# Two attention layers on one core: a new opening, transfers issued by step, maxima by one SBUF-to-SBUF transfer, and projections in smaller pieces

## The chip, the cores and the metric

The kernel runs on one core of one Trainium2 chip. The core has TensorE (matmuls, results in PSUM), VectorE, ScalarE, GpSimd (POOL in the profile) and SyncE (SP), which here only issues transfers; each engine works through its own list in order and waits on semaphores. The metric is the device time of one execution in microseconds (us); lower is better. Before the change it is 1560.88 us, the median of three runs (1560.4 to 1565.4).

## The reference

Two residual attention layers over x of shape (16, 256, 512): 16 batches, 256 channels, 512 positions. The same 0/1 mask of shape (16, 512) serves both. The first layer has 8 heads of 32 channels, one projection that is query, key and value at once, and an output projection; the second has 16 heads of 16 channels and three projections.

```python
def _L0_cond_ref(x, mask, Wq, Wo):
    xt = jnp.transpose(x, (0, 2, 1))
    q = xt @ Wq.T
    qh = q.reshape(B, T, NH, dk).transpose(0, 2, 1, 3)
    scores = scale * jnp.einsum('bhqd,bhkd->bhqk', qh, qh)
    logits = (scores * cmask + (1.0 - cmask) * NEG) * rmask
    attn = jax.nn.softmax(logits, axis=-1)
    ctx = jnp.einsum('bhqk,bhkd->bhqd', attn, qh)
    ...
    out = ctx @ Wo.T
def _L1_cond_ref(x, mask, Wq, Wk, Wv, b):
    ...
    Q, K, V = (proj(Wq), proj(Wk), proj(Wv))
    att = jnp.einsum('bhqd,bhkd->bhqk', Q, K) * (1.0 / math.sqrt(Dh))
    att = att + b[0]
    att = att * m + (1.0 - m) * NEG_INF
    att = jax.nn.softmax(att, axis=-1)
    y = jnp.einsum('bhqk,bhkd->bhqd', att, V)
x = x + _L0_cond_ref(x, cond_2048, L0_cond_Wq, L0_cond_Wo)
x = x + _L1_cond_ref(x, cond_2048, L1_cond_Wq, L1_cond_Wk, L1_cond_Wv, L1_cond_b)
```

## The kernel before

The work is cut into 32 batches: m = 0 to 15 are the first layer's, 16 to 31 the second's. A batch has groups of four heads, two in the first layer and four in the second, 96 groups in all. A group has eight steps, so there are 768 steps t; s is the step within a batch. A step handles two heads and one block of 128 positions.

Every step has two score products. S (`scores`, L776) gives queries by keys; VectorE takes the row maxima from it (`reduce`, L639). T (`scores_t`, L793) gives keys by queries with the maxima already subtracted; ScalarE takes exp of it (`exponent`, L554). The maxima get into T as extra rows of `q_tile`: the 128 rows hold the query in a high and a low part (32-row blocks for the products of parts), and spare rows hold mask terms ("edges") and the maxima. `split_max` makes a high and a low part of a group's maxima and transposes them into `max_t`; `store_max` (L567) writes them to DRAM, `load_max` (L575 and L581) reads them back as rows of `q_tile`. Both are issued by ScalarE: the store at step 3 of the group before, the load at step 6.

S runs AHEAD = 14 steps before T. S and T share three PSUM buffers `pair` in turn, so a product waits until the buffer's tenant of three products earlier has been read: the second S of a pair of steps waits for the exp of the pair's first T, and a T waits for a reduction of an S two steps earlier.

`attend` (L809) multiplies exp's results with the values every second step. In the first layer the sums of exp are made by GpSimd and VectorE (`add_first` L431, `add_next` L659) and by `total` (L820, L822); in the second they come out of `attend`. They go to `sums_flat` by a transfer (`spread_sums`), are inverted by VectorE (`invert`, L665), go to DRAM and come back spread over the partitions (`store_inv`, `load_inv`), and GpSimd scales the context.

Projections of later batches (`unit`, L753; the first layer's transposes of the values L739) stand between the steps where `units_at` puts them, by the tables UNITS0 and UNITS1. They share one PSUM bank, `misc`, with `total`. In the second layer a unit of six matmuls stands as two pieces of three after the even steps. O is the first layer's output projection; VectorE adds the residual to it (`add_resid`, L670). GpSimd splits x and the projections into high and low parts (`split_x` L394 and L396, `low_q0`, `split1`).

SyncE's list sets the transfers. For each group it holds a whole half of the next operands (`stack_half`, L256 to L264: six pieces of 256 KB and the edges), then the residual's load, then the sums, then `store_inv` and `load_inv`. In the second layer the stack goes with groups 0 and 1 of a batch.

In the opening GpSimd fills `q_tile` and VectorE `k_tile` with zeros, the first three batches are projected, then 14 S steps run, and then the loop of T begins.

Of the kernel before, what the change touches and what calls it, by code (L numbers as in the profile page):

```python
# [5 lines left out]
F32 = mybir.dt.float32  # L6
# [9 lines left out]
AHEAD = 14  # L16


def build(nc, x, mask, wq0_t, wo0_t, wq1_t, wk1_t, wv1_t, bias, ident_in, out):
# [40 lines left out]
    def max_loads(gg):  # L60
        return 16 * (gg + 1) if gg < 2 * B else 16 * (2 * B + 2 * (gg + 1 - 2 * B))

    stack_need = {}
    stack_total = {(h, p): 0 for h in range(2) for p in range(2)}
    for m in range(M):
        for half in range(2):
            stack_total[half, m % 2] += 16 * (8 if m < B else 10)
            stack_need[m, half] = stack_total[half, m % 2]

# [8 lines left out]
    UNITS0 = {0: (("V", 0, 2),), 4: (("V", 1, 2),), 6: (("Q", 0, 3),), 8: (("Q", 1, 3),),  # L78
              12: (("O", 0, -1),), 14: (("O", 1, -1),)}
    UNITS1 = {4: ("V", 0, 1), 8: ("V", 1, 1), 16: ("Q", 0, 2), 20: ("Q", 1, 2), 24: ("K", 0, 2), 28: ("K", 1, 2)}  # L80

    def units_at(m, s):
# [4 lines left out]
        elif m == B - 3:  # L87
            table = {0: ("V", 0, B - 1), 4: ("V", 1, B - 1), 6: ("Q", 0, B), 8: ("Q", 1, B),
# [3 lines left out]
        elif m == B - 2:  # L92
            table = {0: ("K", 0, B), 4: ("K", 1, B), 6: ("V", 0, B), 8: ("V", 1, B),
# [3 lines left out]
        elif m == B - 1:  # L97
            table = {0: ("Q", 0, B + 1), 4: ("Q", 1, B + 1), 6: ("K", 0, B + 1), 8: ("K", 1, B + 1),
# [3 lines left out]
        else:  # L102
            for first in (s, s - 2):
                if first in UNITS1:
                    kind, half, ahead = UNITS1[first]
                    if m + ahead < M:
                        yield kind, half, m + ahead, (s - first) // 2, 2
# [10 lines left out]
    with ExitStack() as ctx:  # L118
# [10 lines left out]
        q_edges = dram("q_edges", (2, B, 4, T))  # L129
        k_edges = dram("k_edges", (2, B, 4, T))  # L130
        max_rows = dram("max_rows", (6 * B, P, 32))
# [40 lines left out]
        mrow_lo = [k_edge_sb[0][:, 1], k_edge_sb[1][:, 1]]  # L172
# [11 lines left out]
        tiles_set = sem("tiles_set")  # L184
        ident_loaded = sem("ident_loaded")
# [19 lines left out]
        max_stored = sem("max_stored")  # L205
# [23 lines left out]
        def _(sp):  # L229
# [13 lines left out]
            def stack_half(m, half):  # L243
                par = m % 2
                loaded = stack_loaded[half, par]
                hs = slice(4 * half, 4 * half + 4)
                if m >= 2:
                    sp.wait_ge(t_full, step0(m - 2) + 4 * groups(m - 2) * (half + 1))
# [63 lines left out]
            for r in range(2):  # L312
                sp.dma_start(q_edge_sb[0][:, r], mask).then_inc(keep_loaded, 16)
# [560 lines left out]
```

## Time and profile before

| what | us |
|---|---|
| median of three runs | 1560.88 |
| the profiled execution | 1566.32 |
| its span, first to last instruction | 1564.5 |
| TensorE matmuls busy | 1397.0 |
| VectorE busy | 1137.0 |
| ScalarE busy | 956.5 |
| GpSimd busy | 751.5 |

The profile is one execution. Its own time is 5.4 us over the median, and 1.8 us of it lie outside the span. Busy shares are means over stages of different limits: matmuls are pipelined, so a busy TensorE is not one at its peak. Idle time of an engine counts only where another waits for it.

### The profile page before, as it was taken

How to read it: one execution, taken by the hardware profiler on the slowest of the kernel's cores; microseconds unless marked ns; L12 is line 12 of the kernel's file. 1: busy time of each engine (PE TensorE's matmuls, PEld its weight loads, DVE VectorE, ACT ScalarE, POOL GpSimd, SP SyncE). 2: the span in 40 equal slices, each digit the busy share in tenths (PEclk: the TensorE clock that was granted, in tenths of full speed). 3: DMA queues.
4: the chain of work that ended last, by engine and by line, in shares of the span. 5: the costliest groups of instructions: out<-in, count | busy, mean ns of one | idle time of the engine just before them, and what ended most of it. 6: DMA issues, size and time to landing. Idle time of an engine off the chain costs nothing.

```text
span 1564.5 us, 22690 instructions
## 1 busy us (share of the span) xinstructions
PE 1397.0 (89%) x7872; PEld 609.8 (39%) x7872; DVE 1137.0 (73%) x1265; ACT 956.5 (61%) x1089; POOL 751.5 (48%) x524
## 2 busy tenths in 40 slices
PE   3799999999999999989989989988999899899874
PEld 2454444444444445433333333333333333333321
DVE  5687767777777777768777777767887777777781
ACT  2265556555555554546667667666776667677664
POOL 7555555555666564524344434534443543445212
PEclk9999999999999999989999999999999999999898
DMA  6334445555554544343443344344334433433402
GB/s 188 126 115 147 148 148 159 156 156 161 163 151 150 148 147 122 114 131 94 130 118 108 115 132 129 96 125 132 109 116 145 130 103 123 127 96 101 138 25 70
DMA packets 157298, 199.03 MB, mean 127 GB/s; under 512 B 62496, under 2 KB 63904, under 8 KB 157120
## 3 DMA queue, kind: packets, MB, share of 16 engines
q1 hardware_dynamic: 130752, 194.43, 40.6%
q10 hardware_dynamic: 26432, 3.15, 1.4%
q8 instruction: 63, 1.03, 0.3%
q14 instruction: 51, 0.42, 0.1%
HBM read 76.42 MB, written 19.66 MB: 61 GB/s over the span
## 4 chain that ended last, share of the span: by engine, by line
PE 56%; DMA 15%; DVE 9%; ACT 7%; issue 5%; SPq 4%; POOL 1%; ACTq 0%; POOLq 0%; DVEq 0%
PE ctx_bank L809 16%; PE pair L793 16%; PE misc L753 11%; PE pair L776 10%; DMA q_tile<-max_rows 8%; ACT probs L554 6%; DVE row_max L639 4%; DMA resid<-in_x 4%; DVE acc_y L659 4%; SPq L256 2%; PE misc L820 1%; DMA inv_rows<-inv_flat 1%; PE misc L822 1%; ACT v L524 1%; DMA inv_sum<-inv_rows 1%
## 5 line engine op out<-in xcount | busy, mean ns | idle before, releaser
L639 DVE TENSOR_REDUCE row_max<-pair 128x2 f32<-128x1024 f32 x768 | 928.0, 1217 | 272.6 <-PE pair L776 269.1
L554 ACT ACTIVATE probs<-pair 128x1024 f32<-128x1024 f32 x768 | 783.2, 1026 | 540.2 <-PE pair L793 513.5
L793 PE MATMUL pair<-q_tile,k_tile 64*128 64x512 f32 (+1 forms) x1536 | 444.3, 480 | 53.1 <-DMA q_tile<-max_rows 34.8
L776 PE MATMUL pair<-k_tile,q_tile 64*128 64x512 f32 (+1 forms) x1536 | 380.5, 414 | 52.6 <-ACT probs L554 47.4
L809 PE MATMUL ctx_bank<-probs,v 128*32 128x512 f32 x3072 | 416.1, 614 | 4.9 <-ACT ctx_sb L563 3.1
L793 PEld LDWEIGHTS pair<-q_tile,k_tile 64*128 64x128 f32 (+1 forms) x1536 | 179.0, 188 | 492.3 <-issue 293.8
L442 POOL TENSOR_TENSOR ctx_sb<-ctx_sb,inv_sum 128x512 f32<-128x512 f32 x64 | 81.9, 1280 | 422.0 <-DMA inv_sum<-inv_rows 414.7
L776 PEld LDWEIGHTS pair<-k_tile,q_tile 64*128 64x128 f32 (+1 forms) x1536 | 195.4, 191 | 117.4 <-ACT probs L554 80.7
L431 POOL TENSOR_TENSOR acc_y<-probs 128x1024 f32<-128x1024 f32 x64 | 151.2, 2385 | 13.1 <-ACT probs L554 11.4
L440 POOL TENSOR_TENSOR context<-ctx_sb,inv_sum 128x512 f32<-128x512 f32 x32 | 41.1, 1285 | 215.8 <-issue 107.3
L809 PEld LDWEIGHTS ctx_bank<-probs,v 128*32 128x32 f32 x3072 | 61.4, 108 | 138.6 <-issue 131.9
L445 POOL TENSOR_TENSOR acc_y<-ctx_sb,acc_y 128x512 f32<-128x512 f32 x64 | 81.8, 1278 | 66.4 <-DMA acc_y<-x_scratch 59.3
L659 DVE TENSOR_TENSOR acc_y<-acc_y,probs 128x1024 f32<-128x1024 f32 x64 | 102.7, 1605 | 2.9 <-POOL acc_y L431 2.9
L665 DVE RECIPROCAL inv_flat<-sums_flat 128x16 f32<-128x16 f32 x96 | 23.7, 247 | 85.6 <-DMA sums_flat<-ctx_sb 81.7
L753 PE MATMUL misc<-x_hi,w_hi_q 128*128 128x512 f32 x128 | 61.2, 478 | 23.6 <-POOL x_lo L396 21.0
L396 POOL TENSOR_TENSOR x_lo<-x_tile,x_hi 128x1024 fp32r<-128x1024 f32 x32 | 75.9, 2371 | 2.6
L403 POOL TENSOR_TENSOR raw_k<-raw_q,mask_b 128x512 f32<-128x512 f32 x32 | 42.5, 1328 | 65.8 <-issue 49.8
L753 PE MATMUL misc<-context,w_o 128*128 128x512 f32 x128 | 61.4, 602 | 3.5 <-DVE resid L670 1.7
L513 ACT ACTIVATE raw_q<-misc 128x512 f32<-128x512 f32 x64 | 37.9, 592 | 34.6 <-PE misc L753 34.6
L563 ACT ACTIVATE ctx_sb<-ctx_bank 128x512 f32<-128x512 f32 x96 | 56.8, 591 | 1.2 <-PE ctx_bank L809 1.2
L753 PE MATMUL misc<-x_lo,w_hi_q 128*128 128x512 f32 x128 | 54.1, 423 | 0.0
L753 PE MATMUL misc<-x_hi,w_lo_q 128*128 128x512 f32 x128 | 54.0, 422 | 0.0
(64 smaller groups left out, 1036.7 us busy)
## 6 DMA issues: line engine op xcount, KB each, us to landing
q_tile<-hi_q SPq DMA_DIRECT2D x96, 256.0 KB
k_tile<-hi_k SPq DMA_DIRECT2D x96, 256.0 KB
inv_sum<-inv_rows SPq DMA_DIRECT2D x96, 256.0 KB
q_tile<-lo_q SPq DMA_DIRECT2D x48, 256.0 KB
k_tile<-lo_k SPq DMA_DIRECT2D x48, 256.0 KB
x_tile<-in_x SPq DMA_DIRECT2D x16, 512.0 KB, 5.4
mask_b<-in_mask SPq DMA_DIRECT2D x32, 256.0 KB, 5.9
k_tile<-hi_q SPq DMA_DIRECT2D x32, 256.0 KB
```

What stands on the lines that cost most here:

```text
L396: pool.tensor_tensor(x_lo[:, :], x_tile[:, :], x_hi[:, :].bitcast(F32), ALU.subtract).then_inc(x_split, 1)
L431: pool.tensor_tensor(acc[:, 2 * p:2 * p + 2], probs[:, t % RING], probs[:, (t + 2) % RING], ALU.add).then_inc(acc_first, 1)
L442: pool.tensor_tensor(ctx_sb[:, gg % 2], ctx_sb[:, gg % 2], inv_sum[:, :], ALU.mult).then_inc(normed, 1)
L445: pool.tensor_tensor(y_tile[:, g], ctx_sb[:, gg % 2], y_tile[:, g], ALU.add).then_inc(added, 1)
L554: act.activation(probs[:, t % RING], pair[t_tenancy(t) % 3][:, :], ACT.Exp, scale=SCALE[layer(m)]).then_inc(exp_done, 1)
L563: act.activation(ctx_sb[:, gg % 2], ctx_bank[:, :], ACT.Copy).then_inc(ctx_read, 1)
L639: dve.tensor_reduce(dst, pair[s_tenancy(t) % 3][:, :], AX.X, ALU.max).then_inc(reduce_done, 1)
L659: dve.tensor_tensor(acc[:, 2 * p:2 * p + 2], acc[:, 2 * p:2 * p + 2], probs[:, t % RING], ALU.add).then_inc(acc_next, 1)
L753: done = pe.matmul(o, lhs_t, rhs, start=start, stop=stop)
L776: done = pe.matmul(bank[:, j], q_tile[rows, par, slot, c * P:(c + 1) * P], k_tile[rows, par, slot], start=True, stop=True)
L793: done = pe.matmul(bank[:, j], k_tile[rows, par, slot, c * P:(c + 1) * P], q_tile[rows, par, slot], start=True, stop=True)
L809: done = pe.matmul(ctx_bank[32 * j:32 * j + 32, :], lhs_t, probs[:, (2 * u + j // 2) % RING, j % 2], start=c == 0, stop=c == KC - 1)
```

## The change

The lead of S over T becomes 16 steps, two whole groups. `split_max` then ends a step before the group's end; the maxima are transposed in four blocks of 32x32 into one of two buffers of 32 partitions, and one transfer from SBUF to SBUF takes them to `q_tile`, issued by ScalarE at step 1 of the group before they are used. The extra rows are numbered differently, so that one transfer suffices.

SyncE waits for named steps (`step_reached`) and issues the stack's pieces between them, in the second layer over groups 0, 1 and 2. The sums are sent after two steps of a group (first layer) or three (second), the residual is asked for in the batch's first group.

In the first layer V moves from step 0 to 2 and `total` from step 2 to 1 of a group. In the second, from batch 17 on, Q's halves and K's first are in three pieces of two matmuls, and units stand after 15 of the 16 even steps of a batch.

In the opening ScalarE fills half of each tile and VectorE a quarter of the whole; VectorE masks the first batch's projection straight from PSUM; only batch 0 is projected before S begins, and the units of batches 1 and 2 stand between the S steps.

```diff
-AHEAD = 14
+AHEAD = 16
...
-    UNITS1 = {4: ("V", 0, 1), 8: ("V", 1, 1), 16: ("Q", 0, 2), 20: ("Q", 1, 2), 24: ("K", 0, 2), 28: ("K", 1, 2)}
+    UNITS1 = {0: ("V", 0, 1, 2), 4: ("V", 1, 1, 2), 10: ("Q", 0, 2, 3), 16: ("Q", 1, 2, 3), 22: ("K", 0, 2, 3), 28: ("K", 1, 2, 2)}
...
             for m in range(M):
...
+            for gg in range(6 * B):
+                m, g = batch_of(gg)
...
+                if m < B:
+                    stack = (m + 1, 1) if g == 0 else (m + 2, 0)
+                    step_reached(0)
+                    if stack[0] <= B or g == 0:
+                        stack_half(*stack, 0, 2)
+                    if g == 0 and m >= 2:
+                        store_x1(m - 2)
+                    step_reached(2)
+                    if gg >= 1:
+                        spread_sums(gg - 1)
...
+                    step_reached(4)
...
+                    if g == 0 and m >= 1:
+                        load_resid(m - 1)
...
+                    step_reached(5)
+                    if stack[0] <= B or g == 0:
+                        stack_half(*stack, 5, 8)
...
+                    step_reached(3)
+                    spread_sums(gg - 1)
...
-                act.wait_ge(max_stored, 16 * (gg + 1))
...
+                act.wait_ge(max_t_done, gg + 1)
+                if gg > 0:
+                    act.wait_ge(t_full, 8 * gg - 7)
+                dst = q_tile[63:P:64, par, 4 * g:4 * g + 4] if m < B else q_tile[31:P:32, par, 2 * g:2 * g + 2]
+                act.dma_start(dst.bitcast(F32), max_t[:, gg % 2]).then_inc(max_loaded, 16)
...
-                    if s % 8 == 6 and gg + 1 < 6 * B:
+                    if s % 8 == 1 and gg + 1 < 6 * B:
                         load_max(gg + 1)
...
-                dve.transpose(max_t[:, :], max_split[:, :]).then_inc(max_t_done, 1)
+                if gg > 1:
+                    dve.wait_ge(max_loaded, 16 * (gg - 1))
+                for b in range(4):
+                    done = dve.transpose(max_t[:, gg % 2, 32 * b:32 * b + 32], max_split[32 * b:32 * b + 32, :])
+                done.then_inc(max_t_done, 1)
...
+            start_units = {2: ("Q", 0, 1), 4: ("Q", 1, 1), 5: ("V", 0, 1), 7: ("V", 1, 1), 11: ("Q", 0, 2), 13: ("Q", 1, 2)}
             for t in range(AHEAD):
                 scores(t)
+                if t in start_units:
+                    unit(*start_units[t], 0, 1)
```

How the order moves, first on TensorE in the second layer: two pairs of steps with the pieces of Q's projection, before.

```order
L793 MATMUL pair1<-q_tile,k_tile 128x512 x2
L776 MATMUL pair2<-k_tile,q_tile 128x512 x2
L753 MATMUL misc<-x_hi,w_hi_q1 128x512
L753 MATMUL misc<-x_lo,w_hi_q1 128x512
L753 MATMUL misc<-x_hi,w_lo_q1 128x512
L793 MATMUL pair0<-q_tile,k_tile 128x512 x2
L776 MATMUL pair1<-k_tile,q_tile 128x512 x2
```

And after; T is L867 there, S L850, a projection L827, the context product L883.

```order
L867 MATMUL pair0<-q_tile,k_tile 128x512 x2
L850 MATMUL pair1<-k_tile,q_tile 128x512 x2
L827 MATMUL misc<-x_hi,w_hi_q1 128x512
L827 MATMUL misc<-x_lo,w_hi_q1 128x512
L867 MATMUL pair2<-q_tile,k_tile 128x512 x2
L850 MATMUL pair0<-k_tile,q_tile 128x512 x2
L883 MATMUL ctx_bank<-probs,v1 32x512 x4
L867 MATMUL pair1<-q_tile,k_tile 128x512 x2
L850 MATMUL pair2<-k_tile,q_tile 128x512 x2
L827 MATMUL misc<-x_hi,w_lo_q1 128x512
L827 MATMUL misc<-x_hi,w_hi_q1 128x512
```

Two matmuls instead of three stand between the S of a pair's first step and the T of its second.

On ScalarE, from one load of maxima to the next in the second layer, before (L554 is exp, L563 the read of the context):

```order
L581 DMA q_tile<-max_rows 2x32x32 x2
L554 ACTIVATE probs<-pair 128x1024 x4
L563 ACTIVATE ctx_sb<-ctx_bank 128x512
L554 ACTIVATE probs<-pair 128x1024
L567 DMA max_rows<-max_t 128x32
L554 ACTIVATE probs<-pair 128x1024 x3
```

The same stretch after (L614 is exp, L623 the read of the context):

```order
L632 DMA q_tile<-max_t 4x8x128
L614 ACTIVATE probs<-pair 128x1024
L623 ACTIVATE ctx_sb<-ctx_bank 128x512
L614 ACTIVATE probs<-pair 128x1024 x7
```

The store is gone, and the load stands one exp before the read of the context instead of four.

On SyncE, the first group of a second-layer batch, before:

```order
L256 DMA q_tile<-hi_q 32x4x512
L256 DMA q_tile<-lo_q 32x4x512
L256 DMA q_tile<-hi_q 32x4x512
L256 DMA k_tile<-hi_k 32x4x512 x2
L256 DMA k_tile<-lo_k 32x4x512
L263 DMA q_tile<-q_edges 4x4x512
L264 DMA k_tile<-k_edges 4x4x512
L263 DMA q_tile<-q_edges 4x4x512
L264 DMA k_tile<-k_edges 4x4x512
L275 DMA sums_flat<-ctx_sb 128x1x16
L279 DMA inv_rows<-inv_flat 128x16
L285 DMA inv_sum<-inv_rows 128x1x512
```

And after:

```order
L264 DMA q_tile<-hi_q 32x4x512
L264 DMA q_tile<-lo_q 32x4x512
L286 DMA sums_flat<-ctx_sb 128x1x16
L264 DMA q_tile<-hi_q 32x4x512
L264 DMA k_tile<-hi_k 32x4x512 x2
L248 DMA mask_b<-in_mask 128x512
L264 DMA k_tile<-lo_k 32x4x512
L271 DMA q_tile<-q_edges 8x4x512
L271 DMA k_tile<-k_edges 8x4x512
L290 DMA inv_rows<-inv_flat 128x16
L296 DMA inv_sum<-inv_rows 128x1x512
```

The sums' transfer stood behind ten transfers of the stack and stands behind two.

## Rows read from the trace of the kernel before

**Rows 1.** The page's part 4: the chain that ended last, share of the span by line.

```profile
PE ctx_bank L809 16%; PE pair L793 16%; PE misc L753 11%; PE pair L776 10%; DMA q_tile<-max_rows 8%; ACT probs L554 6%; DVE row_max L639 4%; DMA resid<-in_x 4%; DVE acc_y L659 4%; SPq L256 2%; PE misc L820 1%; DMA inv_rows<-inv_flat 1%; PE misc L822 1%; ACT v L524 1%; DMA inv_sum<-inv_rows 1%
```

**Rows 2.** Timeline, ScalarE: start, us, engine, line, operation, out<-in, count; then idle before.

```profile
68.10 1.02 ACT L554 ACTIVATE probs<-pair 128x1024 f32<-128x1024 f32 x1 [15.05 <-PE pair L793]
...
674.63 1.02 ACT L554 ACTIVATE probs<-pair 128x1024 f32<-128x1024 f32 x1 [1.46 <-PE pair L793]
...
737.27 1.94 ACT L554 ACTIVATE probs<-pair 128x1024 f32<-128x1024 f32 x2 [0.18 <-PE pair L793]
...
1445.39 1.94 ACT L554 ACTIVATE probs<-pair 128x1024 f32<-128x1024 f32 x2 [0.20 <-PE pair L793]
```

**Rows 3.** Timeline of a second-layer stretch: T is L793, S is L776.

```profile
1081.51 0.50 PE L793 MATMUL pair<-q_tile,k_tile 64*128 64x512 f32 x2
...
1084.73 0.50 PE L793 MATMUL pair<-q_tile,k_tile 64*128 64x512 f32 x2
...
1086.39 0.50 PE L793 MATMUL pair<-q_tile,k_tile 64*128 64x512 f32 x2
...
1088.00 0.19 PEld L776 LDWEIGHTS pair<-k_tile,q_tile 64*128 64x128 f32 x2 [1.03 <-ACT probs L554]
...
1089.43 0.50 PE L793 MATMUL pair<-q_tile,k_tile 64*128 64x512 f32 x2
...
1095.50 0.40 PE L753 MATMUL misc<-x_lo,w_hi_q 128*128 128x512 f32 x1
...
1095.74 0.40 PE L753 MATMUL misc<-x_hi,w_lo_q 128*128 128x512 f32 x1
```

**Rows 4.** The same timeline at a group's boundary.

```profile
1090.91 1.27 ACTq L581 DMA_DIRECT2D q_tile<-max_rows  x2
...
1094.49 0.19 PEld L793 LDWEIGHTS pair<-q_tile,k_tile 64*128 64x128 f32 x2 [2.86 <-DMA q_tile<-max_rows]
```

**Rows 5.** Waits of the second layer, 700 to 1540 us: us in total, times, longest.

```profile
PE pair L793 <- DMA q_tile<-max_rows: 34.3, 35, 3.0
...
DVE inv_flat L665 <- DMA sums_flat<-ctx_sb: 68.5, 37, 7.4
```

**Rows 6.** Timeline, TensorE: T of steps 0 and 1, then 4 and 5, of a first-layer batch.

```profile
401.12 0.70 PE L793 MATMUL pair<-q_tile,k_tile 128*128 128x512 f32 x2
...
404.00 0.74 PE L793 MATMUL pair<-q_tile,k_tile 128*128 128x512 f32 x2 [0.47 <-DVE row_max L639]
...
411.46 0.72 PE L793 MATMUL pair<-q_tile,k_tile 128*128 128x512 f32 x2
...
412.84 0.71 PE L793 MATMUL pair<-q_tile,k_tile 128*128 128x512 f32 x2
```

**Rows 7.** Timeline of the tail: the last sums' transfer and its reciprocal.

```profile
1549.11 0.55 SPq L275 DMA_DIRECT2D sums_flat<-ctx_sb  x1
...
1551.03 0.25 DVE L665 RECIPROCAL inv_flat<-sums_flat 128x16 f32<-128x16 f32 x1 [6.63 <-DMA sums_flat<-ctx_sb]
```

**Rows 8.** Groups by line and form: busy us, mean ns of one | idle before.

```profile
L639 DVE TENSOR_REDUCE row_max<-pair 128x2 f32<-128x1024 f32 x768 | 928.0, 1217 | 272.6 <-PE pair L776 269.1
...
L431 POOL TENSOR_TENSOR acc_y<-probs 128x1024 f32<-128x1024 f32 x64 | 151.2, 2385 | 13.1 <-ACT probs L554 11.4 <-PE misc L822 1.6
...
L659 DVE TENSOR_TENSOR acc_y<-acc_y,probs 128x1024 f32<-128x1024 f32 x64 | 102.7, 1605 | 2.9 <-POOL acc_y L431 2.9
...
L653 DVE STREAM_TRANSPOSE max_t<-max_split 128x32 f32<-128x32 f32 x96 | 20.3, 211 | 3.5 <-DVE max_split L649 0.3
...
L670 DVE TENSOR_TENSOR resid<-misc,resid 128x512 f32<-128x512 f32 x32 | 21.1, 660 | 40.3 <-DMA resid<-in_x 38.2 <-PE misc L753 2.1
```

**Rows 9.** Timeline of the opening.

```profile
2.47 6.92 POOL L448 MEMSET q_tile<- 128x8192 f32 x1
...
13.45 0.76 PE L753 MATMUL misc<-x_hi,w_hi_q 128*128 128x512 f32 x1 [13.45 <-POOL x_lo L396]
...
50.13 3.11 PE L776 MATMUL pair<-k_tile,q_tile 128*128 128x512 f32 x8
```

**Rows 10.** DMA issues: count, KB each, median us from issue to landing.

```profile
resid<-in_x SPq DMA_DIRECT2D x16, 512.0 KB, 6.4
```

More of the change, by code:

```diff
@@ L102, in units_at @@
         else:
[L103 to L107, printed above, removed]
+            table = UNITS1 if m > B else UNITS1_FIRST
+            for first in (s, s - 2, s - 4):
+                if first in table:
+                    kind, half, ahead, pieces = table[first]
+                    if m + ahead < M and s - first < 2 * pieces:
+                        yield kind, half, m + ahead, (s - first) // 2, pieces
             if m == B and s in (12, 14):
@@ L241, in load_mask, with stack_part @@
                 sp.dma_start(mask_b[:, :], mask[m % B].unsqueeze(0).broadcast_to([P, T])).then_inc(mask_loaded, 16)
-            def stack_half(m, half):
+            def stack_part(m, half, i):
                 par = m % 2
-                loaded = stack_loaded[half, par]
                 hs = slice(4 * half, 4 * half + 4)
-                if m >= 2:
+                if i == 0 and m >= 2:
                     sp.wait_ge(t_full, step0(m - 2) + 4 * groups(m - 2) * (half + 1))
-                for tile, kind, order in ((q_tile, "Q", ("hi", "lo", "hi")), (k_tile, "Q" if m < B else "K", ("hi", "hi", "lo"))):
+                if i < 6:
+                    tile, kind, blk, part = stack_parts(m)[i]
@@ new lines, in stack_part @@
+                    src = (hi if part == "hi" else lo)[part_buffer(kind, m)]
+                    dst = (q_tile if tile == "q" else k_tile)[blk:P:4, par, hs].rearrange("p s t -> p (s t)")
+                    sp.dma_start(dst.bitcast(F32), src[:, half].bitcast(F32)).then_inc(stack_loaded[half, par], 16)
+                else:
+                    tile, edges = (q_tile, q_edges) if i == 6 else (k_tile, k_edges)
+                    if m < B:
+                        dst, src, rows = tile[31:P:32, par, hs], edges[0][m], 4
+                    else:
+                        dst, src, rows = tile[15:P:16, par, hs], edges[1][m - B], 8
+                    sp.dma_start(dst.bitcast(F32), src.unsqueeze(1).broadcast_to([rows, 4, T])).then_inc(stack_loaded[half, par], 16)
@@ L266, in spread_sums, with stack_half @@
+            def stack_half(m, half, first=0, last=8):
+                for i in range(first, last):
+                    stack_part(m, half, i)
             def spread_sums(gg):
```

313 lines of the change are left out of this document (171 added, 142 removed).

## The prediction

> **What bounds the kernel now.** I read the chain of waits first. By line it is mostly TensorE (context products, the two score products, projections), and the largest item that is no engine is the transfer that puts the row maxima into q_tile, 7.6% of the span [rows 1]. So TensorE's own order sets the end, interrupted by waits. Next I read exp's rows at the start of some batches [rows 2], which cut the span into stages: opening 68.1 us; the first layer's 16 batches from 68.10 to 674.63, 606.5 us or 37.9 each; batch 16, 62.6 us; batches 17 to 29 from 737.27 to 1445.39, 708.1 us or 54.5 each; batches 30 and 31 with the tail, 119.1 us to the span's end at 1564.5 (the small table).
>
> Then the pace inside a second-layer batch. A pair of steps with a projection piece of three matmuls lasts from 1081.51 to 1084.73, 3.22 us, and TensorE has no wait in it. A pair without a piece lasts 3.04 us (1086.39 to 1089.43), nearly as long, because the second S waits 1.03 us for exp [rows 3]. A batch of 12 pairs with a piece and 4 without would take 12 x 3.22 + 4 x 3.04 = 50.8 us; it takes 54.5. The 3.7 us over it stand at the group boundaries: the maxima are asked for at 1090.91 and the first T of the next group starts at 1094.49, its weight load having waited 2.86 us [rows 4]. In the second layer TensorE is charged 34.3 us for that transfer in 35 waits, and VectorE 68.5 us for the sums [rows 5], which then come late because their transfer stands behind the whole stack on SyncE's queue.
>
> In the first layer the trace has a different culprit: VectorE waits 38.2 us for the residual's load, by the row of the residual's addition [rows 8]. The step in which that is felt is step 0: 401.12 to 404.00, 2.88 us, with 0.47 us of it a wait for the reductions, against 1.38 us for the same work at step 4 (411.46 to 412.84) [rows 6].
>
> **The change part by part.**
>
> *Maxima.* With the lead at 16 steps, the reductions of a group end at step 7 of the group before the one that they used to end in step 1 of; store and load become one transfer issued at step 1 and needed at step 8. A small SBUF-to-SBUF transfer is in the trace: the sums leave at 1549.11 and the reciprocal starts at 1551.03, 1.9 us [rows 7]. Seven steps of some 1.55 us are 10.9 us, so the wait goes whole. Alone this is 34.3 us less TensorE idleness in the second layer.
>
> *Sums.* They are sent after three steps of the group instead of behind eight or ten stack transfers, and are needed at step 6: three steps, 4.6 us, against 1.9 us. VectorE's wait goes. It partly ran beside the wait for the maxima, so I do not add 68.5 us; both are in the 3.7 us a batch.
>
> *Pieces in the second layer.* Q of both halves and K of the first are cut in three pieces of two matmuls, laid on nine pairs; six pairs keep three matmuls (V, and K's second half); one pair is empty. A matmul of a piece takes 0.24 us (1095.50 to 1095.74 [rows 3]), so a piece of two makes a pair of 3.22 - 0.24 = 2.98; I take 3.00, since exp must be done by then and is only just. A batch: 6 x 3.22 + 9 x 3.00 + 3.04 = 49.4 us. What is late next is VectorE: its reciprocal (step 6) and the splitting of the maxima (step 7) now stand side by side, and one transpose of 0.21 us becomes four [rows 8]. No row shows a 32x32 transpose; it costs between nothing and 0.21 us more for each of three, and I take 0.2 us of stall a group, 0.8 a batch. So 50.2 us against 54.5: batches 17 to 29 give 13 x 4.3 = 56 us. Ends: 28 us (only the 34.3 us of charged waits, 13 of 16 batches), 66 us (49.4 reached).
>
> *Batches 30 and 31.* Almost no pieces there, so the waits at eight boundaries are what can go: at 0.9 us each, a quarter of 3.7, 7 us, and I take 3 more for the slower matmuls behind such a wait. Together 10 us (4 to 13). The tail after the last exp is not touched.
>
> *Batch 16* keeps its pieces, has two O units and the last first-layer sums besides, and took 8 us more than the next ones. I take 6 us: 3.7 at its four boundaries and a little over 2 of the rest (0 to 9).
>
> *First layer.* The residual is asked for half a batch earlier, V moves from step 0 to 2 and the sums from step 2 to 1. By the steps above, step 0 loses 1.5 us, and steps 1 and 15, which I suppose the same backlog stretches, 0.3 each: 2.1 us a batch. Against it VectorE's work thickens at steps 13 to 15: three reductions at 1.22, two additions at 1.61, two residual additions at 0.66 [rows 8], and the reciprocal and the split, now there too, which I estimate at 1.4 from their short forms (the transpose takes 0.21, now up to four times), come to 9.6 us, in TensorE's 7.1 (three steps of 37.9/16). A reduction ends some 2.4 us into its step and its buffer is wanted two steps on, at 4.7, so 2.3 us of the 2.5 are covered; I let 0.4 us stay. I take 1.7 us for the 15 batches after the first, and 2 us more for the last two, which are slowed by further POOL work: 27 us. Ends: 10 us lost (the paced stack pieces make a first S wait now and then), 40 won.
>
> One rule of the Trainium skill speaks against this term. Row first: the additions L659 average 1605 ns and POOL's L431 2385 ns, and a reduction over as many columns is 1217 [rows 8]. The Trainium skill's "SBUF — State Buffer", section "SBUF: two separate sides", says that a VectorE operation with two SBUF inputs and a GpSimd operation that reads SBUF exclude each other, and whichever comes later blocks until the other has ended. The surplus of some 0.4 us in the mean of 1605 agrees in direction. By that rule an addition at the thickened end of a batch could cost up to a whole POOL operation, not 0.4 us; this is a rival below.
>
> *Opening.* POOL's fill of 6.92 us goes to ScalarE and VectorE, so the first projection, now at 13.45, can start about 5 us earlier. Now three batches are projected before the first S, from 13.45 to 50.13, 12.2 us each [rows 9]; then 14 reductions run, and the first exp is at 68.10 [rows 2]. After it one batch comes before the first S: 8.4 + 12.2, and 1.5 for the masking that now passes through VectorE, make 22 us. Sixteen reductions at 1.22 and two splits end at 43 us if the other two batches' units hide behind them; laid end to end, those add 15 us. I take 50: 18 us, ends 10 and 25.
>
> Sum: 18 + 27 + 6 + 56 + 10 = 117 us from a profiled execution of 1566.3 (span 1564.5): 1449. That execution was 5.4 us above the median of the runs, so I forecast 1444.
>
> **Rivals.**
>
> *Pieces of two bring nothing* (0.12). The second S of a pair still finds exp unfinished, and pairs cost 3.2. For it: in the empty pair the wait is 1.03 us, and two matmuls with their gap fill little more than half of that. Against: the empty pair would then be no faster either, and it is 3.04. It costs 9 x 0.2 = 1.8 us in 13 batches, 23 us: 1467.
>
> *VectorE becomes the bound of the second layer* (0.10). Its work in a batch is 32 x 1.22 + 4 x 1.4 = 44.6 us of 50, and reciprocal and split are adjacent. If every group loses 0.9 us instead of 0.2 there, 0.7 x 4 x 14 = 39 us: 1483. Against: the same two-step slack, here 3.1 - 2.1 = 1.0 us.
>
> *The shared port takes the first layer's gain* (0.07). Each of the two additions at a batch's end stands behind a whole POOL addition of 2.39 us, not its mean share of 0.4: 4 us more, so TensorE is 4.4 us late where 2.1 were won. The 15 batches then lose 2.3 where the sum wins 1.7, 60 us: 1504; with one addition of the two blocked, half of it: 1474. Against: POOL's additions of a group are asked for at steps 3 and 4 and 2 x 2.39 us later, at step 5 or 6, they are over.
>
> *The paced stack comes late* (0.05; the other side). The last three transfers of each half now leave after step 5 and the first S that needs them is at step 8 in the first layer; the edges are among them. Issue takes 2 us, and the residual's load shows 6.4 us from issue to landing [rows 10]: 8.4 us against three steps of 2.3, so TensorE would wait at each half. From 1.9 us at each of 62 halves the 117 us are gone and the kernel is slower; at 2.5 us it takes 1444 + 155 = 1599. Against: the residual has twice the bytes of a stack piece and sixteen times those of the edges, and the second layer gives ten steps instead of three.
>
> **How the numbers follow.** The forecast case, 1444, has 0.66 and its own range 1424 to 1464; the rivals 0.12, 0.10, 0.07, 0.05. The range for all is 1412 to 1490: below it the far ends of the terms together, above it the far end of the shared port, late pieces, and two rivals at once. 0.3%, 4.7 us, is what a measurement of this kernel can tell from none. Faster 0.95; the late pieces reach the other side in part of their 0.05: same 0.02, slower 0.03.
>
> **What would show it.** Right: no wait of T for the maxima's transfer; the first exp near 50 us; 15 of 16 pairs of a second-layer batch at 3.0 or 3.2 us and the batch at 50; VectorE without waits for sums or residual; first-layer step 0 without a wait. Wrong: T or S waiting for the reductions at steps 0 and 1 of each group; S waiting for q_tile or k_tile transfers at a group's start; pairs with two matmuls at 3.2; the first exp after 58.

## The result and the profile after

The changed kernel takes 1502.1 us (median of 4 runs, 1499.1 to 1507.7) against 1562.1 before: a ratio of 0.962, 95% interval 0.958 to 0.965. It is faster by 60 us, half of the 117 us forecast. The profiled execution took 1504.5 us (span 1502.7), so it is 55 us above the 1449 of my sum. The page's busy line, then the chain by line of its part 4, answer to [rows 1]:

```profile
PE 1384.3 (92%) x7872; PEld 607.5 (40%) x7872; DVE 1235.6 (82%) x1555; ACT 966.0 (64%) x1092; POOL 744.1 (50%) x522
...
PE pair L867 18%; PE ctx_bank L883 16%; PE misc L827 14%; PE pair L850 12%; DVE row_max L719 9%; ACT probs L614 3%; DVE max_split L727 3%; DMA sums_flat<-ctx_sb 2%; PE misc L894 2%; DVE max_t L734 2%; DVE acc_y L741 2%; PE misc L896 2%; DVE max_split L729 2%; PE misc L813 1%; ACT raw_q L573 1%
```

The transfer of the maxima, 8% of the chain before, is gone from it. What came in its place is VectorE: the reductions L719 doubled to 9%, and the split of the maxima (cast L727, transposes L734) is on the chain for the first time. The start rows of exp cut the span as in [rows 2] (first exp, batch 16, batch 17, batch 30):

```profile
46.56 1.01 ACT L614 ACTIVATE probs<-pair 128x1024 f32<-128x1024 f32 x1
...
637.73 1.02 ACT L614 ACTIVATE probs<-pair 128x1024 f32<-128x1024 f32 x1 [0.84 <-PE pair L867]
...
701.86 1.03 ACT L614 ACTIVATE probs<-pair 128x1024 f32<-128x1024 f32 x1
...
1393.08 1.03 ACT L614 ACTIVATE probs<-pair 128x1024 f32<-128x1024 f32 x1
```

| us | before | forecast | after | missed |
|---|---|---|---|---|
| opening, to the first exp | 68.1 | 50 | 46.6 | -3.4 |
| first layer, 16 batches | 606.5 | 579.5 | 591.2 | 11.7 |
| batch 16 | 62.6 | 56.6 | 64.1 | 7.5 |
| batches 17 to 29 | 708.1 | 652.1 | 691.2 | 39.1 |
| batches 30, 31 and tail | 119.1 | 109.1 | 109.6 | 0.5 |

The miss is in the 13 steady batches of the second layer: 53.2 us each instead of 50.2. These are waits of the changed kernel from 660 to 1480 us, by engine and line (us in total, times, longest), against [rows 5]:

```profile
PEld pair L867 <- DVE row_max L719: 103.8, 104, 2.1
...
PE pair L867 <- DVE row_max L719: 29.4, 41, 1.2
...
DVE inv_flat L747 <- DMA sums_flat<-ctx_sb: 10.7, 6, 6.3
```

No T waits for the maxima any more, and VectorE's wait for the sums fell from 68.5 to 10.7 us. T's weight load now waits 103.8 us for the reductions, against this row of the kernel before (700 to 1540 us):

```profile
PEld pair L793 <- DVE row_max L639: 37.2, 45, 1.7
```

What such a wait costs is read from the length of the steps, because some of these waits belong to the normal pace of a pair. Where T is late is seen in one batch. This is the timeline of the changed kernel at step 7, where the reductions of a group end (T is L867, S is L850):

```profile
871.65 1.23 DVE L719 TENSOR_REDUCE row_max<-pair 128x2 f32<-128x1024 f32 x1
872.23 2.38 POOL L452 TENSOR_TENSOR x_lo<-x_tile,x_hi 128x1024 fp32r<-128x1024 f32 x1
...
872.91 1.72 DVE L727 CAST max_split<-row_max 128x16 fp32r<-128x16 f32 x1
...
874.67 0.18 DVE L729 TENSOR_TENSOR max_split<-row_max,max_split 128x16 fp32r<-128x16 f32 x1
874.88 0.84 DVE L734 STREAM_TRANSPOSE max_t<-max_split 32x32 f32<-32x32 f32 x4
875.66 3.43 DVE L719 TENSOR_REDUCE row_max<-pair 128x2 f32<-128x1024 f32 x3
...
876.89 0.50 PE L867 MATMUL pair<-q_tile,k_tile 64*128 64x512 f32 x2 [1.24 <-DVE row_max L719]
```

The cast of 16 elements a partition takes 1.72 us and ends at 874.63, 20 ns after GpSimd's x_lo (874.61). Elsewhere the same cast takes 0.17. The split thus does not end a step before the group's end, as the section on the change has it: it starts 0.4 us after T of step 8 (872.54) and ends in step 9. The next reductions stand behind it, the buffer of S is free late, and T of step 10, the last row, starts after 1.24 us of waiting. At step 31 it is the subtraction, beside GpSimd's masking of K; the last row is T of step 2 of the next batch:

```profile
859.40 0.17 DVE L727 CAST max_split<-row_max 128x16 fp32r<-128x16 f32 x1
859.50 1.28 POOL L474 TENSOR_TENSOR raw_k<-raw_k,mask_b 128x512 f32<-128x512 f32 x1 [1.26 <-ACT raw_k L579]
859.61 1.20 DVE L729 TENSOR_TENSOR max_split<-row_max,max_split 128x16 fp32r<-128x16 f32 x1
...
862.85 0.50 PE L867 MATMUL pair<-q_tile,k_tile 64*128 64x512 f32 x2 [0.53 <-DVE row_max L719]
```

By position in a batch, over the 13 batches: the split at step 7 has the cast at 1.72 us each time, that at 31 the subtraction at 1.20, that at 23 a cast of 0.53 in the mean (0.17 to 1.27), and that at 15 a subtraction of 0.46. The median pairs right after them take 4.35, 3.82, 3.46 and 3.10 us, where undisturbed ones take 3.04 (8, 9), 3.22 (0, 1), 3.05 (24, 25) and 3.05 (16, 17): lost are 1.3, 0.6, 0.4 and 0.05 us. After step 23 not all of it is the split: in three of the 13 batches the reciprocal at step 22 waited 0.5 to 1.2 us for the sums. These are the groups of the whole execution (busy us, mean ns, idle before), against L653 of [rows 8]:

```profile
L734 DVE STREAM_TRANSPOSE max_t<-max_split 32x32 f32<-32x32 f32 x384 | 76.9, 200 | 7.4 <-DVE max_split L729 0.3
...
L727 DVE CAST max_split<-row_max 128x16 fp32r<-128x16 f32 x96 | 61.3, 639 | 3.3
L729 DVE TENSOR_TENSOR max_split<-row_max,max_split 128x16 fp32r<-128x16 f32 x96 | 36.0, 375 | 3.3
```

VectorE thus has 57 us more of transposes and 54 us more of casts and subtractions. Two theories follow. A: the short operations stand behind a whole GpSimd operation, and that is what T pays. B: VectorE simply works more at a group's end, the transposes above all. C is my old rival: pairs with two matmuls bring nothing.

In three of the 13 batches a further 2.7 us follow at steps 9 to 12. These windows of one of them (start:end, length, busy of PE, PEld, DVE, ACT, POOL, granted clock, DMA) show what goes with it:

```profile
1030.00:1036.00 6.00, 4.11 (x29) 1.43 (x21) 5.69 (x9) 3.20 (x5) 2.40 (x2) 0.88 0.47 115
1036.00:1042.00 6.00, 6.00 (x22) 2.02 (x22) 3.12 (x3) 3.15 (x4) 2.55 (x2) 0.55 0.25 84
```

TensorE idled 1.9 us in the first window, and the granted clock then fell to 0.55, near the lower of its two levels (1.2 GHz). In the ten other batches the same stall was followed by a clock of 1.00, and no run here shows what sets the three apart.

### The profile page after: what moved, and what is told of

It is laid out like the page before. It is cut to its first block, busy times and chain, and to the rows that moved or that the text cites. A ratio compares the mean times of both kernels' runs of the same rounds, so it can differ in the third digit from the quotient of the medians.

```text
span 1502.7 us, 22966 instructions
## 1 busy us (share of the span) xinstructions
PE 1384.3 (92%) x7872; PEld 607.5 (40%) x7872; DVE 1235.6 (82%) x1555; ACT 966.0 (64%) x1092; POOL 744.1 (50%) x522
## 4 chain that ended last, share of the span: by engine, by line
PE 65%; DVE 18%; issue 8%; ACT 4%; DMA 3%; ACTq 1%; POOL 0%; SPq 0%; POOLq 0%; DVEq 0%
PE pair L867 18%; PE ctx_bank L883 16%; PE misc L827 14%; PE pair L850 12%; DVE row_max L719 9%; ACT probs L614 3%; DVE max_split L727 3%; DMA sums_flat<-ctx_sb 2%; PE misc L894 2%; DVE max_t L734 2%; DVE acc_y L741 2%; PE misc L896 2%; DVE max_split L729 2%; PE misc L813 1%; ACT raw_q L573 1%
## 5 line engine op out<-in xcount | busy, mean ns | idle before, releaser
L719 DVE TENSOR_REDUCE row_max<-pair 128x2 f32<-128x1024 f32 x768 | 916.7, 1211 | 190.3 <-PE pair L850 184.4
L614 ACT ACTIVATE probs<-pair 128x1024 f32<-128x1024 f32 x768 | 783.6, 1026 | 427.0 <-PE pair L867 416.9
L867 PE MATMUL pair<-q_tile,k_tile 64*128 64x512 f32 (+1 forms) x1536 | 443.6, 480 | 42.5 <-DVE row_max L719 42.1
L883 PE MATMUL ctx_bank<-probs,v 128*32 128x512 f32 x3072 | 412.3, 608 | 7.8 <-ACT ctx_sb L623 3.2
L850 PE MATMUL pair<-k_tile,q_tile 64*128 64x512 f32 (+1 forms) x1536 | 381.3, 415 | 28.1 <-ACT probs L614 23.5
L867 PEld LDWEIGHTS pair<-q_tile,k_tile 64*128 64x128 f32 (+1 forms) x1536 | 178.7, 186 | 466.9 <-issue 308.3
L850 PEld LDWEIGHTS pair<-k_tile,q_tile 64*128 64x128 f32 (+1 forms) x1536 | 191.1, 189 | 92.9 <-ACT probs L614 50.9
L883 PEld LDWEIGHTS ctx_bank<-probs,v 128*32 128x32 f32 x3072 | 61.9, 108 | 132.7 <-issue 125.3
L741 DVE TENSOR_TENSOR acc_y<-acc_y,probs 128x1024 f32<-128x1024 f32 x64 | 101.5, 1586 | 0.5
L734 DVE STREAM_TRANSPOSE max_t<-max_split 32x32 f32<-32x32 f32 x384 | 76.9, 200 | 7.4 <-DVE max_split L729 0.3
L827 PE MATMUL misc<-context,w_o 128*128 128x512 f32 x128 | 62.4, 610 | 5.1 <-POOL context L496 5.1
L827 PE MATMUL misc<-x_hi,w_hi_q 128*128 128x512 f32 x128 | 56.3, 440 | 10.8 <-DVE w_lo_q L689 8.7
L727 DVE CAST max_split<-row_max 128x16 fp32r<-128x16 f32 x96 | 61.3, 639 | 3.3
L638 ACT ACTIVATE sums_sb<-misc 128x512 f32<-128x512 f32 x32 | 19.1, 598 | 68.3 <-PE misc L896 68.3
L450 POOL CAST x_hi<-x_tile 128x1024 fp32r<-128x1024 f32 x32 | 42.8, 1338 | 37.0 <-PE misc L827 35.4
L623 ACT ACTIVATE ctx_sb<-ctx_bank 128x512 f32<-128x512 f32 x96 | 56.9, 593 | 1.2 <-PE ctx_bank L883 1.2
```

What stands on the lines that cost most here:

```text
L614: act.activation(probs[:, t % RING], pair[t_tenancy(t) % 3][:, :], ACT.Exp, scale=SCALE[layer(m)]).then_inc(exp_done, 1)
L719: dve.tensor_reduce(dst, pair[s_tenancy(t) % 3][:, :], AX.X, ALU.max).then_inc(reduce_done, 1)
L727: dve.tensor_copy(parts[:, 0].bitcast(F32R), src).then_inc(max_hi_done, 1)
L734: done = dve.transpose(max_t[:, gg % 2, 32 * b:32 * b + 32], max_split[32 * b:32 * b + 32, :])
L741: dve.tensor_tensor(acc[:, 2 * p:2 * p + 2], acc[:, 2 * p:2 * p + 2], probs[:, t % RING], ALU.add).then_inc(acc_next, 1)
L827: done = pe.matmul(o, lhs_t, rhs, start=start, stop=stop)
```

## The experiments

**GpSimd waits for the split, second layer.** GpSimd alone is changed:

```diff
+ after_split = {7: 3, 16: 4, 22: 5, 31: 6}
+ if m > B and s in after_split:
+     pool.wait_ge(max_split_done, group0(m) + after_split[s])
```

> The changed kernel with one edit: in batches 17 to 29 GpSimd waits, before four of its operations (the splitting of x at step 7, Q's halves at 16 and 22, K's second half at 31), until VectorE has done the cast and the subtraction of the maxima of the group whose reductions end just there. VectorE's own work is unchanged, to the instruction. Theory A (VectorE's 16-element cast and subtraction stand behind a whole GpSimd operation, and the reductions that follow make S and T late): the cast at step 7 falls from 1.72 to about 0.18 us, the subtraction at step 31 from 1.20 to 0.18, the pairs at steps 0, 8 and 24 lose 0.6, 1.3 and 0.4 us, so 13 x 2.3 = 30 us: 1472 (1465 to 1485), batches 17 to 29 at 50.9. Theory B (VectorE simply has more work there: four transposes of 0.84 us beside the reciprocal): nothing changes, 1500 to 1506, or it is slower where x_lo comes late for Q's first piece. Theory C (pairs with two matmuls are no faster): no change either.

Measured: 1484.1 us, ratio 0.951 (0.946 to 0.955). 18 of the 30 us came. Its timeline at step 7 (T is L870, the split L730 to L737):

```profile
815.01 0.17 DVE L730 CAST max_split<-row_max 128x16 fp32r<-128x16 f32 x1
...
815.22 0.17 DVE L732 TENSOR_TENSOR max_split<-row_max,max_split 128x16 fp32r<-128x16 f32 x1
815.42 0.84 DVE L737 STREAM_TRANSPOSE max_t<-max_split 32x32 f32<-32x32 f32 x4
815.46 1.04 POOL L450 CAST x_hi<-x_tile 128x1024 fp32r<-128x1024 f32 x1 [4.41 <-DVE max_split L732]
...
816.57 2.37 POOL L452 TENSOR_TENSOR x_lo<-x_tile,x_hi 128x1024 fp32r<-128x1024 f32 x1
817.68 0.19 PEld L870 LDWEIGHTS pair<-q_tile,k_tile 64*128 64x128 f32 x2 [0.84 <-DVE row_max L722]
...
819.08 0.47 PE L830 MATMUL misc<-x_hi,w_hi_q 128*128 128x512 f32 x1 [0.67 <-POOL x_lo L452]
```

The cast is back at 0.17 us, T of step 10 (817.68) starts 3.05 us after T of step 8, the normal pace of a pair, and the median pairs after steps 7 and 31 are 3.04 and 3.22: the losses of 1.3 and 0.6 us are gone, without a change of VectorE's program. B falls. Two new losses hold the rest: the last row's 0.67 us, in which Q's first piece waits for the later x_lo (13 times, 8.7 us), and steps 24 and 25, now 3.9 us in the median and 4.2 in the mean. There the reciprocal waited up to 3.6 us (in 11 of the 13 batches 0.4 us or more) for sums that SyncE sends right behind y's 512 KB:

```profile
833.56 0.62 SPq L313 DMA_DIRECT2D acc_y<-x_scratch  x1
834.28 0.58 SPq L286 DMA_DIRECT2D sums_flat<-ctx_sb  x1
...
841.63 0.25 DVE L750 RECIPROCAL inv_flat<-sums_flat 128x16 f32<-128x16 f32 x1 [2.89 <-DMA sums_flat<-ctx_sb]
```

**The same in the first layer too.**

```diff
  if s == 15:
+     pool.wait_ge(max_split_done, group0(m) + 4)
      split_x(m + 4)
```

> As the run before, and in the first layer too GpSimd starts the splitting of x at step 15 only after VectorE has split the maxima that are due there. In the changed kernel the cast at that place takes 1.5 us, behind x_lo of 2.37 us, and the next batch's step 0 starts with T waiting 1.09 us for the reductions. Theory A: that wait goes in some 13 batches, 13 us more than the run before: 1459 (1450 to 1472). Theory B: no change against 1502. Mixed: if only the second layer is decided by the port, it equals the run before.

Measured: 1486.1 us, ratio 0.952 (0.947 to 0.956): no gain over the run before. In the changed kernel the place looks as the second layer's (the cast beside x_lo, then T of steps 1 and 2):

```profile
339.08 2.37 POOL L452 TENSOR_TENSOR x_lo<-x_tile,x_hi 128x1024 fp32r<-128x1024 f32 x1
339.97 1.51 DVE L727 CAST max_split<-row_max 128x16 fp32r<-128x16 f32 x1
339.99 0.30 PEld L867 LDWEIGHTS pair<-q_tile,k_tile 128*128 128x128 f32 x2 [1.09 <-DVE row_max L719]
...
343.83 0.30 PEld L867 LDWEIGHTS pair<-q_tile,k_tile 128*128 128x128 f32 x2 [0.84 <-DVE row_max L719]
```

With the gate this cast falls from 1.51 to 0.17 us in the median, but step 1, into which it runs, stays at 3.84 us: the cast cost T nothing here. Step 0 falls from 1.84 to 1.46 us, 0.4 us a batch or some 5 us, too few for these times, and half of it is there in the run before too (1.65), which has no gate in the first layer. I had read the wait of 1.09 us as the cast's. But it ends at 339.99, when the cast has only just begun: it was for a reduction ahead of it. What is shorter ahead of that reduction is the first of the two additions L741 at the batch's end, beside GpSimd's low part of Q: 2.18 us in the changed kernel, 1.79 with the gate, in the median. The expectation of 13 us was wrong.

**The old pieces.** `table = UNITS1_FIRST` in all second-layer batches, x split at step 11, Q at 20 and 24.

> The changed kernel with the second layer's projections laid as before (pieces of three matmuls in 12 pairs, x split at step 11, Q at 20 and 24); opening, maxima, sums and stack stay changed. Theory A: the pieces of two are worth 9 x 0.22 = 2.0 us a batch, 26 us, but with them came the collision at step 7 (1.3 us a batch, 17 us), so 1502 + 26 - 17 = 1511 (1503 to 1520). Theory B: the loss at the group ends stays and the 26 us go: 1528. Theory C (pieces of two bring nothing): 1485 to 1502.

Measured: 1504.3 us, ratio 0.963 (0.958 to 0.968), 2 us from the changed kernel: inside A's range, but too near C's 1502 to tell the two apart. The steps decide. The split at step 7 takes 1.26 us again (no x_lo beside it), and the pair after it 3.23, what three matmuls take without a loss; it was 4.35. Pairs with three matmuls are 3.22 where those with two were 3.05 or, where ScalarE also reads the context, 3.20. So pieces of two do work in six of their nine pairs, and the collision that came with their earlier x took it back: batches 17 to 29 take 686.0 us here and 691.2 in the changed kernel, so as made the new pieces won nothing.

**O later in batch 16.** O at steps 14 and 15 instead of 12 and 14.

> The changed kernel with the last two output projections of the first layer in batch 16 at steps 14 and 15 instead of 12 and 14. Theory: at step 12 TensorE waits 5.1 us for the last scaled context, whose inverse sums are asked for only at 656.16 us behind six stack pieces on SyncE's queue, and the matmuls behind that wait run slowly; from step 14 on nothing waits. Batch 16 falls from 64.1 to 56 to 58 us and the time by 6 to 8 us: 1495. Rival: O's two halves, now in neighbouring steps, wait for VectorE's addition between them, or batch 16 is long because of its first-layer sums and the slow clock: 0 to -2 us, 1500 to 1502.

Measured: 1500.4 us, ratio 0.961 (0.957 to 0.965); batch 16 62.7 instead of 64.1. The time is the rival's, but not for its reasons. In the changed kernel the last first-layer context (POOL) comes so late that O's half (PE L827) waits 5 us:

```profile
656.16 0.55 SPq L296 DMA_DIRECT2D inv_sum<-inv_rows  x1
...
662.53 1.26 POOL L496 TENSOR_TENSOR context<-ctx_sb,inv_sum 128x512 f32<-128x512 f32 x1 [17.06 <-issue]
...
663.94 3.75 PE L827 MATMUL misc<-context,w_o 128*128 128x512 f32 x4 [5.12 <-POOL context L496]
```

Moved, O still waits 1.7 us, but steps 12 to 15 take 10.9 us instead of 16.2, 5.3 us less where 6 to 8 were expected. Steps 24 to 27 take 11.2 us instead of 7.8 and give most of it back. They took 9.9 and 10.1 in the second run and with the old pieces, where O stands as in the change, so that this loss comes from moving O is not shown. And in the eight runs with O as in the change and the new pieces batch 16 took 61.6 to 65.3 us: one execution can't tell 62.7 from 64.1.

**The gates, and the two new losses mended.** On the second run: Q's and K's pieces with x_lo come last, and y is asked for after the sums.

```diff
+ if pieces == 3:
+     terms = [(c, x_hi, w) for c in range(C) for w in (w_hi[w0], w_lo[w0])] + [(c, x_lo, w_hi[w0]) for c in range(C)]
...
- if g == 2:
-     load_y(m - B)
  step_reached(3)
  spread_sums(gg - 1)
...
  elif g == 2:
+     load_y(m - B)
```

> The gates of the run before last (GpSimd waits for the split of the maxima, in both layers), and two edits for what they laid bare. There step 10 lasts 2.04 us instead of 1.40, because Q's first piece waits for x_lo, which now ends later: the pieces with x_lo are put last, so that only the third piece waits. And steps 24 and 25 last 3.9 us instead of 3.05 in the median and up to 6, because VectorE's reciprocal waits up to 6 us for sums that are sent behind y's 512 KB: y is now asked for after the sums. Theory A: batches 17 to 29 come to about 50.1 us, 25 us less in 13 batches: 1460 (1453 to 1468). Rival: the collision is only moved (GpSimd's later operations meet other VectorE work), and the time stays at 1475 to 1486.

Measured: 1477.3 us (1471.1 to 1481.2), ratio 0.944 (0.940 to 0.949). In the profiled execution six of the 13 batches take 50.2 to 50.3 us, with all pairs near 3.04 to 3.23: there the forecast's 50.2 is reached. The seven others lose 0.5 to 4 us at steps 0, 24 and 25, so the median is 50.8 and the mean 51.1. Of the 42 us expected against 1502, 25 came. (This run and the next three ran on another chip, where the kernel before takes 1566.2 us, the last two on a third, 1562.0: across chips the ratios compare better than the times.) The 6 us of the expectation were a misreading: in the two gated runs waits of the reciprocal of over 4 us stand in batch 31 alone.

**Four more transposes** in each split, into a spare tile; everything else as in the run before.

> The run before with four more transposes of 0.21 us in every split of the maxima, into a spare tile that nothing reads. In the changed kernel a split (cast, subtraction, transposes) of 1.5 us costs TensorE nothing, one of 2.2 us 0.6 us and one of 2.7 us 1.3 us, so some 1.45 us are covered. A (only what goes beyond that cover is paid): the split grows from 1.25 to 2.1 us and costs 0.6 us in each of 62 second-layer groups, 37 us. B (every us that VectorE works more at a group's end is paid): 0.84 x 62 = 52 us, and 13 us in the first layer: 65. If VectorE's load doesn't matter without a collision: 0 to 10 us.

Measured: 1511.9 us, ratio 0.966 (0.962 to 0.970): 34.6 us more than the run before on the same chip. The four pairs after a split, those that begin with steps 0, 8, 16 and 24, take 3.66, 3.65, 3.66 and 3.66 us instead of 3.22, 3.04, 3.05 and 3.05: three are 0.61 us longer, as A said, and the first, whose projection made it 0.18 longer already, 0.44. One of them, at step 8 (T of step 8 stands at 935.36, of step 10 in the last row):

```profile
935.73 0.17 DVE L731 CAST max_split<-row_max 128x16 fp32r<-128x16 f32 x1
...
936.15 0.84 DVE L738 STREAM_TRANSPOSE max_t_spare<-max_split 32x32 f32<-32x32 f32 x4
...
937.01 0.84 DVE L740 STREAM_TRANSPOSE max_t<-max_split 32x32 f32<-32x32 f32 x4
...
939.01 0.50 PE L881 MATMUL pair<-q_tile,k_tile 64*128 64x512 f32 x2 [0.54 <-DVE row_max L723]
```

This gives the cover: the split grew from 1.26 to 2.12 us, and what goes beyond 1.5 us is paid.

**The first layer's second sums at step 10.** `s == (10 if m < B and gg % 2 else 1)` for TensorE's sums and ScalarE's read of them.

> The changed kernel with the first layer's second sums of a batch at step 10, where they stood before, instead of step 9; the first stay at step 1. Steps 8 to 11 took 9.50 us before and take 9.97 now: the sums now follow a projection of six matmuls in the step before, 4.2 us pass without a T, ScalarE has nothing left to do, and the next pair waits for exp. If that is the cause, 0.47 us come back in 15 batches: 7 us, 1495. Rival: the stretch is longer because VectorE or SyncE are late there; then nothing changes, 1500 to 1504.

Measured: 1494.1 us, ratio 0.955 (0.951 to 0.959). Steps 8 to 11 take 9.50 instead of 9.97 us in the median, the first layer 584.1 instead of 591.2 (588.8 to 594.5 in the seven other runs that neither moved its sums nor added transposes). That the place of the sums is the cause is shown by moving them back; the way to it, through a ScalarE with nothing to do, is argued.

**Everything together,** with the two O units late and the inverse sums of batch 16 asked for earlier.

> Everything together: gates, order of the pieces, y after the sums, the first layer's sums at step 10, and in batch 16 the two O units at steps 14 and 15 with the inverse sums asked for earlier (sums sent after step 2, reciprocal at step 4, its store and load before the last stack pieces). If the parts add up: 1460 less 7 for the sums and 6 for batch 16, 1447 (1438 to 1458), which is what was forecast for the change. Rival: the parts overlap, and it is no faster than the gates with the two edits, 1460.

Measured: 1464.1 us (1459.5 to 1469.4), ratio 0.936 (0.932 to 0.940): the best version, 38 us below the changed kernel (which ran on another chip), though not the 1447 expected. In its profiled execution (span 1457.7) the first layer takes 580.1 (forecast 579.5), batch 16 60.1 (56.6), batches 17 to 29 662.7 (652.1), 50.8 each in the median where 50.26 is what the median pairs add up to. One batch shows what is left: the same collision with another partner, y's addition, whose data came late (the last row is T of step 26):

```profile
1232.03 1.28 POOL L504 TENSOR_TENSOR acc_y<-ctx_sb,acc_y 128x512 f32<-128x512 f32 x1 [1.34 <-DMA acc_y<-x_scratch]
1232.13 1.22 DVE L734 CAST max_split<-row_max 128x16 fp32r<-128x16 f32 x1
...
1235.59 0.50 PE L882 MATMUL pair<-q_tile,k_tile 64*128 64x512 f32 x2 [1.71 <-DVE row_max L726]
```

**A GpSimd operation put beside the split that had none.** On the gates with the two edits, at step 15 of batches 17 to 29, first a subtraction, then a fill (shortened):

```diff
+ if s == 15:
+     pool.wait_ge(reduce_done, step0(m) + s + AHEAD)
+     pool.tensor_tensor(spare, same, same, ALU.subtract)    # second kernel: pool.memset(spare, 0.0)
```

> The gates with the two edits, and in batches 17 to 29 one more GpSimd operation, a subtraction over 128x1024 into a spare tile, started when the reduction of step 14 ends, so that it runs into the split of the maxima at step 15, which costs nothing without it (steps 16 and 17 take 3.04 us). VectorE's work is the same. Theory A: the cast or the subtraction of the maxima stands behind it for about 1 us, the split grows from 1.25 to some 2.2 us, and beyond a cover of 1.45 us T is late: steps 16 and 17 take 3.8 us, 13 x 0.75 = 10 us more than the gates with the two edits, and no other step changes. If GpSimd's operations beside a split do no harm by themselves: no change.

> As the run before, with a fill of 128x3072 zeros in place of the subtraction: GpSimd writes SBUF for about as long, but reads nothing. If any GpSimd operation on SBUF holds the short VectorE operations up, cast or subtraction are stretched as in the run before and some 10 us are lost. If it needs a GpSimd operation that reads, the subtraction (two inputs) stays at 0.18 us; the cast may still wait.

Measured: 1478.8 us, ratio 0.945 (0.943 to 0.948), and 1478.4, ratio 0.946 (0.944 to 0.949). Against 0.944 for the kernel without them the times can't tell; the steps can. The first kernel, then the second:

```profile
933.05 1.89 POOL L558 TENSOR_TENSOR spare<-w_hi_q 128x1024 f32<-128x1024 f32 x1 [1.03 <-DVE row_max L729]
...
934.33 0.65 DVE L737 CAST max_split<-row_max 128x16 fp32r<-128x16 f32 x1
```

```profile
928.51 2.66 POOL L556 MEMSET spare<- 128x3072 f32 x1 [1.71 <-DVE row_max L727]
...
929.87 1.33 DVE L735 CAST max_split<-row_max 128x16 fp32r<-128x16 f32 x1
931.23 0.17 DVE L737 TENSOR_TENSOR max_split<-row_max,max_split 128x16 fp32r<-128x16 f32 x1
...
933.45 0.50 PE L883 MATMUL pair<-q_tile,k_tile 64*128 64x512 f32 x2 [0.84 <-DVE row_max L727]
```

Both times the cast ends 30 to 40 ns after the GpSimd operation (934.94 and 931.17), and of the median pairs only that of steps 16 and 17 grows: from 3.05 to 3.27 and to 3.96. The last row is T of step 18. A fill that reads nothing blocks the cast as well. The subtraction never met the fill, so that half of the question stays open. I had expected a surplus of the cast of 1 us and a loss of 0.75: the first kernel had 0.5 and 0.23, the second 1.2 and 0.91.

## Why the prediction was wrong

The opening (18 us forecast, 21.5 measured) and batches 30, 31 and the tail (10 and 9.5) came out as forecast in number; their terms were not tested one by one. (In the opening ScalarE fills all of `q_tile` and half of `k_tile`, three quarters, and not half of each.) So were the first steps of the main term: the wait for the maxima went whole and that for the sums nearly so, and the six pairs with two matmuls in which ScalarE reads no context came to 3.05 us for 3.00 forecast. The other three took 3.20, so a batch without any collision takes 50.3 us, 0.9 above the sum of 49.4; that is as much as I had put in for stalls, by chance.

The step that failed is "I take 0.2 us of stall a group, 0.8 a batch". I had sized it by VectorE's own work, one transpose of 0.21 us that becomes four. Those cost 0.84 us, and without a collision they cost TensorE nothing: the pairs after a split are then no longer than others. What I left out of the step is what stands beside the split once it moves from step 1 to step 7: x_lo at step 7, Q's halves at 16 and 22, K's mask at 31. With the cover of 1.5 us each loss follows from the split's length: 2.81 us from the cast's start to the transposes' end at step 7 costs 1.31, 2.1 with the extra transposes 0.61, 2.41 with the fill 0.91, 1.73 with the subtraction 0.23, 1.27 nothing. The split at step 31, 2.28 us, costs 0.60 rather than 0.78, since its pair is 0.18 us longer and covers more. The median losses of the four groups add up to 2.35 us a batch, collisions but for a little of the 0.4 after step 23, and three of 13 batches lose 2.7 us more behind a lowered clock: 13 x 2.35 + 3 x 2.7 = 38.7 us, against 39.1 missed.

I had the rule at hand and set it against the wrong operation. The Trainium skill, "SBUF — State Buffer", section "SBUF: two separate sides", says that a VectorE operation with two SBUF inputs and a GpSimd operation that reads SBUF exclude each other for a whole instruction, and so do a VectorE operation in a mode that uses both ports and any GpSimd operation. The trace agrees for the subtraction, which has two inputs: 1.20 us at step 31, beside a masking that reads. The cast has one input, so it falls under the rule only by its mode, which no trace here shows; that a fill holds it up (1.33 us) fits. I weighed the rule for the long additions L659 of the first layer, whose mean is unchanged (1605 ns before, 1586 now), as a rival of 0.07. What grows tenfold are the shortest operations of all, in the second layer. Rows of before would have warned me, the cast's own group, whose mean of 271 ns stands well above the 175 of the subtraction of the same size; I did not read them:

```profile
L647 DVE CAST max_split<-row_max 128x16 fp32r<-128x16 f32 x96 | 26.0, 271 | 3.3
...
L649 DVE TENSOR_TENSOR max_split<-row_max,max_split 128x16 fp32r<-128x16 f32 x96 | 16.8, 175 | 3.3
```

The rival "VectorE becomes the bound of the second layer" gave 0.9 us a group, 53.0 a batch, and 53.2 was measured; but its cause, VectorE's own work, is not what the gates removed. Its size is right by chance: the four groups lose 1.3, 0.6, 0.4 and 0.05.

The first layer's 27 us came to 15.4, by two sizes. Steps 0 to 3 gained 1.16 us a batch where I counted 1.8; and I did not count what the sums cost at their new place behind Q's second half, 0.47 us a batch at steps 8 to 11, 7 us, which the run with the sums at step 10 gave back. Steps 12 to 15 gained 0.3 us a batch, more than I had put down. The port's share is at most the 0.4 us of step 0, by the long addition, and was paid before the change too (that addition took 2.12 us in the median).

Batch 16 was forecast 6 us shorter and is 1.5 longer, which with 61.6 to 65.3 us in other runs means no shorter. I had not followed SyncE's queue for the one batch in which O needs the last inverse sums at step 12. With them asked for earlier and O later it took 60.1 in one execution. Why not 56.6 is settled only in part: steps 24 to 27 lost 4 us there, for a reason that stays open.

Batches lose 0.3 to 4 us at steps 0, 24 and 25 even with all gates, and the trace of the last version has a partner for each. At step 0 it is the subtraction or the cast at step 31 beside GpSimd's low part of K (three batches, 0.85 to 1.19 us), once beside the masking at the end of batch 16, which has no gate. At steps 24 and 25 it is the cast or the subtraction beside y's addition (0.86 to 1.25 us), or a reciprocal that waits 0.6 to 1.8 us for the sums, or both. No run took these out, so that is read and not tested.

## What to carry to other kernels

When a change moves a short VectorE operation between SBUF tiles, list what GpSimd starts in the same step: its cost is then not its own 0.2 us but what is left of the GpSimd operation, and it can be bought back by letting GpSimd start one operation later, as far as nothing else waits for GpSimd (the first gated run got 18 of 30 us). Read the mean of a group against its shortest row: a surplus is a wait that the profile counts as busy. And measure the cover once (here 1.5 us at a group's end), since only what goes beyond it is paid.

## What the hardware showed that I had not expected

A VectorE cast of 128x16 takes 0.17 us alone and 1.72 us beside x_lo in batches 17 to 29 (once 2.11 us, in the first layer), counted as busy. In the traces of all 12 kernels 557 of these casts and subtractions last over 0.2 us, and each of them ends 24 to 39 ns after a GpSimd operation does. Reductions that read PSUM (1.2 us) and 32x32 transposes (0.20 us each) were not stretched: in the changed kernel 68 reductions lie whole inside a GpSimd operation and take 1.21 us in the mean, as elsewhere, and in the first gated run four transposes from 815.42 took 0.84 us beside x_hi from 815.46. A stall of 1.24 us of T was followed in three of 13 batches by a granted clock of 0.55, in ten by 1.00.
